# Query norms from diagonal blocks of q qᵀ instead of from transposed query tiles, in a gated delta rule layer

### Which function is being tuned?

```python
def _l2norm(x, eps=1e-06):
    return x * lax.rsqrt(jnp.sum(x * x, axis=-1, keepdims=True) + eps)
...
q = _l2norm(q)
k = _l2norm(k)
...
q = q * Dk ** (-0.5)
...
out_i = q_i * jnp.exp(g_i)[..., None] @ state + attn @ v_new
...
xf = xf * lax.rsqrt(jnp.mean(xf * xf, axis=-1, keepdims=True) + eps)
out = w * xf.astype(dt) * jax.nn.silu(gate.astype(jnp.float32))
```

### What was edited?

The query tiles are no longer transposed: their transposes (PE) and their squares (ACT) are dropped, and the counts of transposes in all waits are renumbered by the new function `turned`. In the third slot of a group PE makes, as for the keys, the 32x32 diagonal blocks of the products of the queries with themselves (`dq`, 64 small matmuls into `kq_ps`). DVE multiplies them by the constant that keeps the diagonals, and reduces them to the sums of squares (`qn`, moved from the fourth slot to the third). The products of the chunk that come after in `kq_ps` wait for DVE's multiply.

```diff
-GROUP_AT = {0: ("dk", "dm", "ln", "ab", "dg"), 1: ("dexp", "ntd"), 3: ("qn",), 6: ("xt",)}
+GROUP_AT = {0: ("dk", "dm", "ln", "ab", "dg"), 1: ("dexp", "ntd"), 2: ("dq", "qn"), 6: ("xt",)}
 
-SLOT = ["J.expand", "C.ks", "J.gate", "F.a", "A.p0", "A.dk", "C.og", "F.x", "A.t0", ...
+SLOT = ["J.expand", "C.ks", "J.gate", "F.a", "A.p0", "A.dk", "A.dq", "C.og", "F.x", "A.t0", ...
...
-            if 0 <= x < SLOTS:
+            if 0 <= x < SLOTS and not (name[:2] == "tr" and KG <= x % CT < 2 * KG):
                 yield name, x + CT
...
+def turned(a):
+    n, t = divmod(a, CT)
+    return 2 * (n * (CT - KG) + min(t, KG) + max(t - 2 * KG, 0))
...
-            def diagonal_keys(n):
-                par = n % 2
-                pe.wait_ge(at_ready, max((n - 1) * NC + 1, NC))
-                pe.wait_ge(silu_done, n * CT + KG)
+            def diagonal_blocks(n, first, done):
                 for c in range(NC):
                     for kh in range(KG):
                         for b in range(NB):
                             k0 = c * C + b * B
                             m = pe.matmul(kq_ps[b * B:(b + 1) * B, (c * KG + kh) * B:(c * KG + kh + 1) * B],
-                                          kq[:, par, kh, k0:k0 + B], kq[:, par, kh, k0:k0 + B], start=True, stop=True)
-                m.then_inc(kkd_mm, 1)
+                                          kq[:, n % 2, first + kh, k0:k0 + B], kq[:, n % 2, first + kh, k0:k0 + B], start=True, stop=True)
+                m.then_inc(done, 1)
+
+            def diagonal_keys(n):
+                pe.wait_ge(at_ready, max((n - 1) * NC + 1, NC))
+                pe.wait_ge(silu_done, n * CT + KG)
+                diagonal_blocks(n, 0, kkd_mm)
+
+            def diagonal_queries(n):
+                pe.wait_ge(at_ready, max((n - 1) * NC + 3, NC))
+                pe.wait_ge(silu_done, n * CT + 2 * KG)
+                pe.wait_ge(kkd_taken, n)
+                diagonal_blocks(n, KG, qqd_mm)
...
                     if c == 0:
-                        pe.wait_ge(kkd_taken, g)
+                        pe.wait_ge(qqd_taken, g)
+                    if c == 3 and g < G:
+                        pe.wait_ge(qqd_taken, g + 1)
...
-                    if t < KG:
-                        act.wait_ge(su_mm, max(7 * (n - 1), 7))
-                        m = act.activation(ktok[:, par, 4 * hf:4 * hf + 4, t, :], src, ACT.Copy)
-                    else:
-                        act.wait_ge(tr_done, 2 * a + hf)
-                        for j in range(4):
-                            c = 4 * hf + j
-                            m = act.activation(junk[:, j, :], src[:, j, :], ACT.Square, accum_out=qraw[:, par, t - KG, c:c + 1])
-                    m.then_inc(tr_done, 1)
+                    act.wait_ge(su_mm, max(7 * (n - 1), 7))
+                    act.activation(ktok[:, par, 4 * hf:4 * hf + 4, t, :], src, ACT.Copy).then_inc(tr_done, 1)
...
+                elif name == "dq":
+                    dve.wait_ge(qqd_mm, n)
+                    if n > 1:
+                        dve.wait_ge(qraw_done, n - 1)
+                    dve.tensor_tensor(squared[:, :, :], kq_ps[:, :].rearrange("p (a i) -> p a i", a=16),
+                                      cst[:, DIAG:DIAG + B].unsqueeze(1).broadcast_to([P, 16, B]), ALU.mult).then_inc(qqd_taken, 1)
...
                 elif name == "qn":
-                    dve.wait_ge(tr_done, 2 * (n * CT + 2 * KG))
+                    dve.wait_ge(qqd_taken, n)
+                    dve.tensor_reduce(qraw[:, par, :, :].rearrange("p c k -> p (c k)"), squared[:, :, :], AX.X, ALU.add).then_inc(qraw_done, 1)
+                    dve.wait_ge(qraw_done, n)
                     dve.tensor_scalar(qn[:, par, :, :], qraw[:, par, :, :], L2_EPS, RMS_EPS * DK, ALU.add, ALU.mult).then_inc(qn_done, 1)
...
-                                      qn[:, par, :, c:c + 1].broadcast_to([P, KG, 2]), ALU.add).then_inc(msq_ready, 1)
+                                      qn[:, par, c, :].unsqueeze(2).broadcast_to([P, KG, 2]), ALU.add).then_inc(msq_ready, 1)
```

More of the change, by code:

```diff
@@ L51 @@
 INV_FIRST = {2: {"va": 0, "vb": 1, "vc": 2}, 3: {"va": 3, "vb": 4, "vc": 5}, 4: {"va": 6, "vb": 7, "vc": 8}, 5: {"va": 9, "vb": 10}}
-GROUP_AT = {0: ("dk", "dm", "ln", "ab", "dg"), 1: ("dexp", "ntd"), 3: ("qn",), 6: ("xt",)}
-SLOT = ["J.expand", "C.ks", "J.gate", "F.a", "A.p0", "A.dk", "C.og", "F.x", "A.t0", "C.y", "A.dexp", "J.mask", "F.ha", "J.kq", "F.b", "C.ot", "C.o",
+GROUP_AT = {0: ("dk", "dm", "ln", "ab", "dg"), 1: ("dexp", "ntd"), 2: ("dq", "qn"), 6: ("xt",)}
+SLOT = ["J.expand", "C.ks", "J.gate", "F.a", "A.p0", "A.dk", "A.dq", "C.og", "F.x", "A.t0", "C.y", "A.dexp", "J.mask", "F.ha", "J.kq", "F.b", "C.ot", "C.o",
         "J.nt", "A.v0", "A.t1", "C.su", "F.hb", "A.tr0", "J.y4", "A.ntd", "A.dm", "J.z", "F.c", "A.va", "J.x4", "A.xt", "A.ln", "A.ab",
@@ L152, in build @@
         rows = sb("rows", [P, 2, VG * C], BF16)
-        kraw, qraw = sb("kraw", [P, 2, NC, KG]), sb("qraw", [P, 2, KG, NC])
+        kraw, qraw = sb("kraw", [P, 2, NC, KG]), sb("qraw", [P, 2, NC, KG])
         lnk, kabs = sb("lnk", [P, 2, NC, KG]), sb("kabs", [P, 2, NC, KG])
-        qn = sb("qn", [P, 2, KG, NC])
+        qn = sb("qn", [P, 2, NC, KG])
         abias, wpre, wdec = (sb(name, [P, 2, NC, VG]) for name in ("abias", "wpre", "wdec"))
@@ L170, in build @@
         squares = r
-        junk = sb("junk", [P, 4, C])
+        squared = sb("squared", [P, NC * KG, B])
         osum, msq, rho, half = (sb(name, [P, VG]) for name in ("osum", "msq", "rho", "half"))
@@ L225, in build @@
             "lnk_done", "kabs_done", "abias_done", "wpre_done", "wdec_done", "qn_done"))
-        gbd_mm, kkd_mm, kkd_taken, kkm_done, kraw_done, dtmp_ready, dexp_done, ntd_ready = (sem(k) for k in (
-            "gbd_mm", "kkd_mm", "kkd_taken", "kkm_done", "kraw_done", "dtmp_ready", "dexp_done", "ntd_ready"))
+        gbd_mm, kkd_mm, kkd_taken, kkm_done, kraw_done, dtmp_ready, dexp_done, ntd_ready, qqd_mm, qqd_taken, qraw_done = (sem(k) for k in (
+            "gbd_mm", "kkd_mm", "kkd_taken", "kkm_done", "kraw_done", "dtmp_ready", "dexp_done", "ntd_ready", "qqd_mm", "qqd_taken", "qraw_done"))
         nt_stored, blk_loaded, inv_init, inv_step, xtu_ready = (sem(k) for k in ("nt_stored", "blk_loaded", "inv_init", "inv_step", "xtu_ready"))
@@ L496, in ffn @@
                     pe.matmul(l2[:, 0:4], ones, small[:, 0:4], start=True, stop=True).then_inc(f["gam"], 1)
-            seed(pe, (proj_ready, 2 * CT), (tr_mm, 2 * CT), (gb_mm, NC), (mask_mm, NC), (kq_mm, NC), (z_mm, NC),
+            seed(pe, (proj_ready, 2 * CT), (tr_mm, turned(CT)), (gb_mm, NC), (mask_mm, NC), (kq_mm, NC), (z_mm, NC),
                  (y4_mm, NC), (x4_mm, NC), (y5_mm, NC), (x5_mm, NC), (ks_mm, 7), (yv_mm, NC), (su_mm, 7), (o_mm, NC), (ogt_mm, NC), (yo_mm, NC))
@@ L519, in tile_step @@
                         pe.wait_ge(silu_done, a + 1)
-                        if t == 2:
+                        if t == 2 * KG:
                             pe.wait_ge(dtmp_ready, 2 * n)
-                    pe.wait_ge(tr_done, 2 * a + hf - (a < 2 * CT))
+                    pe.wait_ge(tr_done, turned(a) + hf - (a < 2 * CT))
                     src = kq[:, par, t, :] if t < 2 * KG else vtmp[:, :]
@@ L548, in diagonal_gates @@
                     if hf == 1:
-                        pe.wait_ge(tr_done, 2 * (n * CT + 1) + 2)
+                        pe.wait_ge(tr_done, turned(n * CT + 2))
                     for cl in range(4):
@@ L628, in chunk_step @@
                         pe.wait_ge(y_ready, u)
-                        pe.wait_ge(tr_done, 2 * (g + 1) * CT)
+                        pe.wait_ge(tr_done, turned((g + 1) * CT))
                     else:
@@ L645, in chunk_step @@
                 elif name == "su" and c < NC - 1:
-                    pe.wait_ge(tr_done, 2 * g * CT + 2 * KG)
+                    pe.wait_ge(tr_done, turned(g * CT + KG))
                     pe.wait_ge(yo_taken, u - 1)
@@ L652, in chunk_step @@
                 elif name == "ot":
-                    pe.wait_ge(tr_done, 2 * min(u + CT + 1, LAST) + 2)
+                    pe.wait_ge(tr_done, turned(min(u + CT + 1, LAST) + 1))
                     if c == 0 and g < G:
@@ L673, in _ @@
                         diagonal_keys(i[0])
+                    elif name == "dq":
+                        diagonal_queries(i[0])
                     elif name == "dg":
@@ L735, in gates @@
                 act.activation(glob[:, 3, :, :], glob[:, 1, :, :], ACT.Exp).then_inc(s_pro["gl"], 1)
-            seed(act, (proj_taken, 2 * CT), (silu_done, CT), (tr_done, 2 * CT), (e_ready, NC), (ad_ready, NC), (z_taken, NC),
+            seed(act, (proj_taken, 2 * CT), (silu_done, CT), (tr_done, turned(CT)), (e_ready, NC), (ad_ready, NC), (z_taken, NC),
                  (x4_ready, NC), (x5_ready, NC), (y_ready, NC), (osq_ready, NC), (ogt_ready, NC))
@@ L773, in tile_step @@
                     else:
-                        act.wait_ge(tr_mm, 2 * a)
```

(7 more changed lines are left out.)

### What did one profiled run look like?

One profiled execution on the slowest core, in us unless ns is written; L12 is line 12 of the kernel. 1 busy time (PEld: TensorE's weight loads), 2 busy tenths in 40 slices (PEclk: granted clock), 3 DMA queues, 4 the chain that ended last, 5 costly groups with the idle time before them and its releaser, 6 DMA issues.

```text
span 1296.8 us, 27266 instructions
## 1 busy us (share of the span) xinstructions
PE 1181.4 (91%) x9582; PEld 827.5 (64%) x9646; DVE 967.2 (75%) x2589; ACT 922.2 (71%) x2372; POOL 368.5 (28%) x283
## 2 busy tenths in 40 slices
PE   5775899999999999999999999999999998689899
PEld 4442576666766666666666676666666666567677
DVE  4686689857995799678986799579957896586442
ACT  3766977887788877888788778887788876333221
POOL 0001333323333332423333223333232333333100
PEclk9888999999999999999999999999999999899999
DMA  4023110131004200411023100420041002400000
GB/s 148 24 49 68 31 42 10 47 70 38 10 9 91 58 10 9 91 27 38 10 62 55 42 8 11 88 58 10 5 83 28 24 24 58 119 1 1 9 9 17
DMA packets 131111, 51.58 MB, mean 40 GB/s; under 512 B 103296, under 2 KB 123584, under 8 KB 130976
## 3 DMA queue, kind: packets, MB, share of 16 engines
q1 hardware_dynamic: 130976, 49.83, 16.9%
HBM read 35.99 MB, written 13.83 MB: 38 GB/s over the span
## 4 chain that ended last, share of the span: by engine, by line
PE 51%; DVE 22%; issue 12%; ACT 11%; DMA 1%; POOL 0%; ACTq 0%; DVEq 0%; SPq 0%; POOLq 0%
PE p L665 8%; PE l L514 7%; PE gb_ps L588 6%; DVE acc L1060 5%; DVE prod L1111 3%; PE tr L525 3%; DVE xu L1115 3%; PE o_ps L642 3%; PE o_ps L643 3%; PE p L650 3%; PE p L633 2%; PE kq_ps L582 2%; PE l L463 2%; DVE r L1136 2%; PE p L623 2%
## 5 line engine op out<-in xcount | busy, mean ns | idle before, releaser
L920 POOL TENSOR_TENSOR rho<-msq,half 128x4 f32<-128x4 f32 x64 | 65.3, 1021 | 738.4 <-DVE msq L1159 738.4
L1060 DVE SCALAR_TENSOR_TENSOR acc<-raw,cw,acc 128x1024 f32<-128x1024 f32 x192 | 261.3, 1362 | 7.1 <-ACT acc L765 4.8
L514 PE MATMUL l<-hT,wp 128*128 128x512 f32 x472 | 225.1, 600 | 15.2 <-ACT acc L765 9.0
L514 PEld LDWEIGHTS l<-hT,wp 128*128 128x128 f32 x472 | 85.2, 192 | 79.5 <-issue 71.6
L665 PE MATMUL p<-wo,ogT 128*128 128x256 f32 x512 | 127.4, 392 | 0.0
L588 PE MATMUL gb_ps<-wz,hT 128*128 128x512 f32 x256 | 127.2, 619 | 0.0
L916 POOL TENSOR_TENSOR qe<-kq,qe 128x512 f32<-128x512 f32 x64 | 110.2, 1721 | 22.4 <-ACT qe L821 22.4
L909 POOL TENSOR_TENSOR xm<-xc,cst 128x512 f32<-128x512 f32 x64 | 81.6, 1275 | 99.6 <-DMA xc<-x_scratch 94.0
L1111 DVE TENSOR_TENSOR prod<-blk,xu 128x126 f32<-128x126 f32 (+35 forms) x488 | 100.1, 246 | 5.6 <-DMA blk<-nt_scratch 4.5
L783 ACT ACTIVATE v<-tr,kabs 128x128 f32<-128x128 f32 x240 | 68.6, 369 | 49.9 <-PE tr L525 49.7
L909 POOL TENSOR_TENSOR xt<-xtc,cst 128x512 f32<-128x512 f32 x64 | 103.8, 1623 | 0.6
(11 more groups left out here) (234 smaller groups left out, 2525.1 us busy)
## 6 DMA issues: line engine op xcount, KB each, us to landing
wp<-wqkvT SPq DMA_DIRECT2D x64, 128.0 KB, 2.2
wz<-wzT SPq DMA_DIRECT2D x8, 512.0 KB, 4.5
nt_scratch<-xtu SPq DMA_DIRECT2D x8, 512.0 KB, 5.0
blk<-nt_scratch SPq DMA_DIRECT2D x8, 512.0 KB, 3.4
wo<-woutT SPq DMA_DIRECT2D x8, 512.0 KB, 3.7
x_scratch<-xu SPq DMA_DIRECT2D x8, 384.0 KB, 4.8
xt_scratch<-xtu SPq DMA_DIRECT2D x8, 384.0 KB, 5.3
xc<-x_scratch SPq DMA_DIRECT2D x8, 384.0 KB, 4.6
```

The lines of the kernel that those rows point to most:

```text
L514: m = pe.matmul(proj_bank(a, hf)[:, :], wp[:, kt, t, :], hT[:, kt, hf * 512:hf * 512 + 512], start=(kt == 0), stop=(kt == KT - 1))
L1060: dve.scalar_tensor_tensor(out=acc[:, a % 2, :], in0=raw[:, a % 2, k:k + S], scalar=cw[:, col, k:k + 1], in1=acc[:, a % 2, :], op0=ALU.mul ...
```

### How fast was the old version?

| | before |
|---|---|
| time, median of three | 1299.86 us |
| the profiled execution's own time | 1298.61 us |
| its span in the profile | 1296.8 us |
| TensorE (PE) matmul busy | 1181.4 us, 91% |
| VectorE (DVE) busy | 967.2 us, 75% |
| ScalarE (ACT) busy | 922.2 us, 71% |
| the chain that ended last, by engine | PE 51%, DVE 22%, issue 12%, ACT 11% |

### What did the forecast say?

The prediction took TensorE to set the pace inside a group; 6.5 us gained on TensorE plus 2 us for ScalarE minus 4 us for VectorE's delay made 4.5 us less, so 1295 us, range 1285 to 1305.

### Did it help?

The kernel now needs 0.59% more time.

The changed kernel takes 1307.70 us, the median of six executions (1302.44 to 1310.87), against 1299.97 us of the kernel before beside it: a ratio of 1.0059, with a 95% interval of 1.0033 to 1.0084. It is slower by 7.7 us. The execution that was profiled took 1302.44 us, the fastest of the six; its span is 1300.6 us.

A forecast was written before the change was run, and what follows sets the result against it.

The forecast's parts named there:

- what is removed: Sixteen transposes fewer per group: 2.1 us a group on TensorE, 17 us in eight groups; ScalarE's dropped squares add 2 us.
- the blocks on TensorE: Second set of 64 block products in each group, priced like the keys' set: 1.30 us, 10 us in eight groups.
- a pace set by TensorE's busy time throughout: Inside a group TensorE sets the pace: busy 17.76 of 18.0 us in the second slot, 16.93 of 17.80 in the third.
- the price of one clean run of blocks for all runs: The keys' set takes 1.30 us; the queries' set was counted at that in all eight groups, 10 us.
- ScalarE's squares: Sixteen squares a group fewer, 0.28 us each plus a read; mostly off the path, 2 us gained, mainly in the starting filling.
- VectorE's part: New multiply and reduce, 0.69 us each, and a wait delay VectorE 2 to 3 us; 0.5 us a group reaches TensorE.
- The predicted wait: In the third slot VectorE, in order, waits for TensorE's 1.9 us projection and blocks; its later work moves back 2 to 3 us.
- The case named as the strongest one to the other side: VectorE's whole 2 us delay reaches TensorE in every group: 16 us against 8.5 us gained, about 1307 us.

### Why was the prediction wrong?

The forecast was 1295 us, 4.5 us faster, with a range to 1305 us; measured were 1307.7 us in two sets of executions, 7.7 us slower than the 1299.97 us before. The main cause is twofold. What the change removes and what it adds cancel in an ordinary group, at 0.26 us to the worse; and in two of seven groups the new run of 64 small products makes TensorE stop for 1.9 to 2.1 us in front of the last three of its 128 matmul records, which costs 5.9 us. With the same products in two runs of 32 the stops are gone and the kernel takes 1303.6 us, against 1307.7 us of the unaltered changed kernel on the same chip.

The forecast had three terms, and the runs price each: 19 us off for what is removed (12.9 us measured, 1287.1 us with the removal alone), 10 us on for the blocks on TensorE (16.6 us, with VectorE's wait for them and the stops), and 4 us on for VectorE (4.0 us for its work alone). Two steps failed, the first and the second: a pace set by TensorE's busy time throughout, and the price of one clean run of blocks for all runs.

*An ordinary group.* VectorE's multiply `nt`, one a chunk, marks the time. The stretch from the one in a group's third chunk to that in its fifth holds nearly all that the change touches, and is the same to 0.04 us in every undisturbed group of a trace. A whole group, from the `nt` of its first chunk to that of the next group's first, shows what the later slots give back:

| kernel | stretch, us | whole group, us | median time, us |
|---|---|---|---|
| before | 34.15 | 139.48 | 1299.9 to 1300.9 |
| transposes and squares removed, nothing added | 32.63 | 138.03 | 1287.1 |
| and VectorE's multiply and reduce | 33.45 | 138.70 | 1291.1 |
| and the blocks on TensorE, in one run (the change) | 34.49; with a stop 36.80, 38.10 | 139.74; with a stop 142.07, 143.36 | 1307.7 |
| the same, VectorE's multiply later | 34.09; with a stop 36.16, 36.16 | 139.34 | 1301.9 |
| the change, blocks in two runs of 32 | 34.85 | 140.10 | 1303.6 |

(A group's eight slots in the kernel before thus take 139.5 us, not the about 141 us given with its profile.)

*What is removed* was priced at 2.1 us a group on TensorE, from four transposes in 0.53 us. The removal alone gives 1.52 us. The rest turned into a wait: in the second slot TensorE already waited 0.80 us for the two small tiles `w` of VectorE, and without the four transposes ahead of them it waits 1.22 us; in the third slot a wait of 0.21 us is new. The step that failed is taking 17.76 us busy of 18.0 for a pace set by TensorE throughout; one wait in the slot was enough to swallow most of the work just ahead of it. Over the whole kernel the removal is worth 12.9 us, where 17 us for TensorE and 2 us for ScalarE were predicted.

*ScalarE's squares* were counted as mostly off the path. The runs agree: ScalarE has 36 us less busy time (885.9 us for 922.2), and the whole removal gives less than the 17 us counted for TensorE by itself. No run takes the squares away alone.

*VectorE's part* was said to reach TensorE with 0.5 us a group, by a wait in VectorE's order. The 4 us are right in sum, but not for that reason: without any wait for the blocks, VectorE's work alone costs 0.82 us of the stretch (33.45 against 32.63), 0.67 us of a whole group, and 4.0 us in the median. The predicted wait is there besides, 2.03 us in front of the multiply, and in the third slot TensorE waits 0.34 us for `w`; that is not the doing of the wait for the blocks alone, as VectorE's work without it makes 0.46 us there. With the multiply moved behind the first convolution step TensorE's wait is gone, a stretch takes 34.09 us, and the kernel 1301.9 us, 5.8 us less. Of those 5.8 us the traces explain 4.6: 0.40 us in seven groups, and 1.8 us because neither stop was followed by half clock in the trace of that kernel. The other 1.2 us is not settled.

*The blocks* were priced at 1.30 us a group, by the same run for the keys. In an ordinary group that was no underestimate: they cost 1.04 us (34.49 against 33.45). What failed is carrying the price of one clean run over to all. In two of seven groups the stretch is 2.3 and 3.6 us longer (36.80 and 38.10 against 34.49), 5.9 us together; in a second trace of the changed kernel the same two groups are longer by 2.1 and 3.6 us, with the stop at the same record. The longer one holds the stop of 2.13 us and behind it 3.4 us at a granted clock of 0.50; the other holds a stop alone. Seven groups at 1.04 us and these 5.9 us make 13.2 us, and the profiled executions with and without the blocks are 13.3 us apart (1302.44 and 1289.15 us). The medians are 16.6 us apart; the other 3.4 us are not settled.

*Why TensorE stops.* No engine or data is named as the releaser. The instruction queue moves 16 KB packets, one for every 256 matmul and weight-load records. In all sixteen stops inside the blocks of the groups, in five traces of four kernels, a packet starts 0.1 to 1.0 us ahead of the stop, and the first product behind the stop comes 2.2 to 2.5 us after that packet's start. Crowded DMA queues are not the reason: in the second stop of the kernel with the blocks made twice that packet is the only one on any queue from 466 to 469.4 us, and TensorE stops for 2.17 us all the same. The stops stay in place when only VectorE's order is changed, so they belong to the place in TensorE's program and not to chance. When the blocks are made twice in a row every group has a stop of 1.8 to 2.2 us, two groups have two of them, 128 matmul records apart, and the kernel takes 1336.3 us, 28.6 us more, where run time accounts for 10. In two runs of 32 with a projection between them no group has one. So a run of 64 products, 128 matmul and 128 weight-load records in 1.3 us, is executed faster than the instructions behind it arrive, and stops when a boundary of loading lies near its start and the next near its end. The boundaries themselves are not in the trace; the reading rests on the 256 records between two stops, and on their place in the doubled run, which moves by 42 or 43 matmul records from group to group and comes round in the third and the sixth, the two groups where the single run is stopped. The Trainium skill, "Runtime: NRT & Kernel Launch", section "Instruction fetch mechanics", says that an engine's instructions are refilled in blocks of 16 KiB, 256 instructions, and that the crossing of a boundary is mostly hidden. The distance of 256 records agrees with the trace; that the crossing is hidden does not hold for these runs.

*The sum.* Seven groups at 0.26 us give 1.8 us, the two stopped groups 5.9 us; 1.4 us go off because the kernel before has one such stop itself, which the changed program doesn't have. That is 6.3 us of the 7.7 measured; the rest is less than the 4 us by which the filling at the start differs between two executions of the changed kernel. In the kernel before the stop is in the run for the keys in the last group that is prepared:

```profile
971.17 1.26 PE L536 MATMUL kq_ps<-kq 128*32 128x32 f32 x124
973.81 0.26 PE L536 MATMUL kq_ps<-kq 128*32 128x32 f32 x4 [1.38 <-issue]
```

It was in the trace that the prediction used, and would have told that such a run can stop. The case named as the strongest one to the other side, 1307 us by 2 us of VectorE's delay in every group, had the right time by luck: moving the multiply out of its wait gives 0.40 us a group, and most of the loss stands in two groups of seven.

What stays open: why the half clock followed one stop and not the other, and what the filling at the start contributes, where the first multiply `nt` stands at 124.15 us in one trace of the changed kernel and at 128.12 us in the other.

### What carries over to other kernels?

Price added small matmuls by their instructions too: here 64 products in a row were stopped in two of seven groups, where the loading of instructions fell badly, and 32, a long matmul and 32 in none. The trace of the same kind of run in the kernel before should be searched for an "issue" gap in the middle before its clean duration is multiplied. Work taken off a busy engine pays only up to its next wait, so look for the wait that follows the work in the same slot, however high the busy share. When a change takes and gives on several engines, run the taking alone: here it was worth 12.9 us, and the replacement cost all of that and 7.7 us more.

### What did the runs show of the hardware?

One packet of the instruction queue, 16 KB, goes with 256 records of TensorE, matmuls and weight loads together: seven more packets for 1792 more records in the changed kernel, eight more for another 2048 with the blocks made twice. From the start of a run of 64 products to the first instruction behind a stop took 3.1 to 3.4 us (450.12 to 453.48, 451.16 to 454.27, 462.61 to 465.97), while the run executes 256 records in 1.3 us without a stop. In the kernel with the blocks made twice this came round once for every 128 matmul records (462.61, 465.97, 469.42): the supply of instructions, not TensorE, then sets the pace, at some 256 records in 3.4 us.

From 128 to 1060 us, behind the filling and ahead of the last group, the granted clock is below 1.00 in no trace but beside such a stop. A stop of 2.1 us was followed in some cases by 3.4 us at the 1.2 GHz level, with TensorE busy throughout, and in others by none (453.50 to 457.00 us at 1.00); in the kernel with the blocks made twice two such stretches are 6.8 us long. What decides it, no run here shows.
